# Rounding the gelu slices on ScalarE instead of VectorE

### What is the reference?

```python
# layer 0, behind the attention
hidden = out @ cproj_w + cproj_b + residual
y = layer_norm(hidden, ln2_w, ln2_b)
y = jax.nn.gelu(y @ fc_w + fc_b, approximate=True)
y = y @ proj_w + proj_b
return hidden + y
# layer 1, behind the attention
out = rmsnorm(attn_out @ out_w + out_b + residual, postnorm_w)
out = jax.nn.gelu(out @ mlp_w1 + mlp_b1) @ mlp_w2 + mlp_b2
return out + residual
```

### Which lines change?

The copy that rounds a gelu slice leaves VectorE's `gelu_parts` and becomes an `ACT.Copy` of ScalarE directly behind the two gelus of the slice, 32 in all. ScalarE takes over the wait for the buffer that it overwrites. VectorE keeps the subtraction and waits for the copy.

```diff
@@ scalar, gelu(j, i)
                 for f in range(2):
                     nc.scalar.activation(gelu_raw[:, i % 2, f, :], bank[:, f * T:f * T + T], ACT.Gelu_apprx_tanh,
                                          bias=col(layer(j), V_FCB, 2 * i + f)).then_inc(drained("H1", j, i) if f else gelu_done, 1)
+                wait_drained(act, "H1", j, i)
+                act.wait_ge(gelu_done, n + 1)
+                if n >= 2:
+                    wait_hid_used(act, n - 2)
+                nc.scalar.activation(hid_hi[:, i % 2], gelu_raw[:, i % 2], ACT.Copy).then_inc(hid_hi_done, 1)
@@ vector
             def gelu_parts(j, i):
-                wait_drained(dve, "H1", j, i)
                 n = SLICES * j + i
-                if n >= 2:
-                    wait_hid_used(dve, n - 2)
-                nc.vector.tensor_copy(hid_hi[:, i % 2], gelu_raw[:, i % 2]).then_inc(hid_hi_done, 1)
                 dve.wait_ge(hid_hi_done, n + 1)
                 nc.vector.tensor_tensor(hid_lo[:, i % 2], gelu_raw[:, i % 2], hid_hi[:, i % 2].bitcast(F32),
                                         ALU.subtract).then_inc(hid_split, 1)
```

### What did one profiled run look like?

The page is one execution under the profiler, slowest core; times in us unless marked ns, Lnnn a source line. Parts: engine busy times, 40 slices in busy tenths (PEclk is TensorE's granted clock), DMA queues, the critical chain, the costliest instruction groups (busy, mean ns, idle before and its releaser), DMA issues.

```text
span 332.6 us, 7002 instructions
## 1 busy us (share of the span) xinstructions
PE 281.6 (85%) x2640; PEld 250.8 (75%) x2640; DVE 225.2 (68%) x425; ACT 186.3 (56%) x355; POOL 111.5 (34%) x135
## 2 busy tenths in 40 slices
PE   0170973698989999999999999999999999999695
PEld 0070941695889889989986998769987799768584
DVE  4989596748647947765894459995798159734632
ACT  3049372436657856773857638786557733683231
POOL 6703020215025624640442404596442402310200
PEclk9997696759999999999999999999999999999999
DMA  6265126612473359258212651238203381000000
GB/s 208 80 212 142 52 61 187 137 32 51 98 168 133 82 117 259 75 125 218 57 36 63 170 118 34 65 99 230 56 1 94 75 218 33 3 33 2 2 32 32
DMA packets 18432, 32.33 MB, mean 97 GB/s; under 512 B 4824, under 2 KB 7520, under 8 KB 18400
## 3 DMA queue, kind: packets, MB, share of 16 engines
q1 hardware_dynamic: 16672, 29.14, 33.6%
q0 software_dynamic: 1728, 2.76, 3.2%
HBM read 10.19 MB, written 1.05 MB: 34 GB/s over the span
## 4 chain that ended last, share of the span: by engine, by line
PE 54%; DVE 18%; issue 8%; ACT 8%; SPq 6%; DMA 4%; POOL 2%; ACTq 0%; DVEq 0%; POOLq 0%
PE bank L379 22%; PE mlp_bank L379 10%; PE o_bank L503 7%; PE bank L469 6%; DVE neg_max L927 5%; PE bank L489 5%; SPq L288 4%; PE bank L416 3%; DVE x_norm L877 3%; ACT probs L731 2%; DVE w_lo L851 1%; PE bank L528 1%; DVE k_lo L913 1%; DMA q_stack<-q_hi 1%; DMA ident_sb<-ident 1%
## 5 line engine op out<-in xcount | busy, mean ns | idle before, releaser
L927 DVE TENSOR_REDUCE neg_max<-bank 128x2 f32<-128x512 f32 (+1 forms) x96 | 60.4, 683 | 16.4 <-PE bank L469 15.8
L751 ACT ACTIVATE gelu_raw<-bank,vec 128x256 f32<-128x256 f32 x64 | 27.0, 473 | 56.4 <-PE bank L379 55.9
L469 PE MATMUL bank<-k_stack,q_stack 97*128 97x128 f32 (+1 forms) x256 | 39.0, 300 | 9.4 <-DMA k_stack<-mask_bias 7.8
L469 PEld LDWEIGHTS bank<-k_stack,q_stack 97*128 97x128 f32 x256 | 35.2, 209 | 10.6 <-DVE q_stack L1024 8.0
L379 PE MATMUL mlp_bank<-w_hi,hid_hi 128*128 128x256 f32 x128 | 37.6, 294 | 3.1 <-DVE hid_lo L995 3.1
L489 PE MATMUL bank<-q_stack,k_stack 98*128 98x256 f32 x192 | 37.4, 307 | 1.8 <-DVE k_lo L913 1.0
L379 PE MATMUL bank<-y_hi,w_hi 128*128 128x256 f32 x128 | 37.4, 292 | 1.4 <-DVE y_lo L891 1.4
L731 ACT ACTIVATE probs<-bank 128x512 f32<-128x512 f32 x64 | 34.6, 613 | 6.1 <-PE bank L489 5.7
L503 PE MATMUL o_bank<-probs,v_ones 128*32 128x128 f32 x768 | 34.9, 282 | 2.8 <-ACT probs L731 2.0
L379 PE MATMUL bank<-y_hi,w_lo 128*128 128x256 f32 x128 | 36.2, 282 | 0.0
L379 PE MATMUL bank<-y_lo,w_hi 128*128 128x256 f32 x128 | 36.2, 282 | 0.0
(11 more groups left out here) (115 smaller groups left out, 723.9 us busy)
## 6 DMA issues: line engine op xcount, KB each, us to landing
q_stack<-q_hi SPq DMA_DIRECT2D x56, 128.0 KB, 3.3
w_raw<-weights SPq DMA_DIRECT2D x24, 256.0 KB, 3.9
k_stack<-k_hi SPq DMA_DIRECT2D x72, 64.0 KB, 2.3
q_stack<-q_lo SPq DMA_DIRECT2D x28, 128.0 KB, 3.5
ctx_raw<-ctxT SPq DMA_DIRECT2D x8, 256.0 KB, 2.8
k_stack<-k_lo SPq DMA_DIRECT2D x32, 64.0 KB
x_sb<-x SPq DMA_DIRECT2D x4, 256.0 KB, 3.0
k_stack<-k_hi POOLq DMA_DIRECT2D x16, 64.0 KB, 2.5
```

Of the source, the lines that this page charges most:

```text
L469: mm = pe.matmul(bank[:, at:at + n * P], q_stack[rows_, p, e, c, cols], k_stack[rows_, slots, p, c, cols], start=True, stop=True)
L751: nc.scalar.activation(gelu_raw[:, i % 2, f, :], bank[:, f * T:f * T + T], ACT.Gelu_apprx_tanh, bias=col(layer(j), V_FCB, 2 * i + f)).then ...
L927: nc.vector.tensor_reduce(neg_max[:, b, first:first + 2 * heads - 1:2], bank[:].rearrange("p (h n) -> p h n", h=heads), AX.X, ALU.max, neg ...
```

### What were the times without the change?

| | |
|---|---|
| time, median of 3 (range) | 334.02 us (333.81 to 339.62) |
| profiled execution: time, span | 334.6 us, 332.6 us |
| busy PE / DVE / ACT / POOL | 281.6 / 225.2 / 186.3 / 111.5 us |
| `gelu_raw` on ACT (L751), x64 | 27.0 us, mean 473 ns |
| `hid_hi` on DVE (L993), x32 | 17.2 us, mean 539 ns |
| `in_hi` on ACT (L672), x8, also 128x512 from SBUF to fp32r | 5.1 us, mean 632 ns |
| `hid_lo` on DVE (L995), x32, shortest/median/longest | 691/693/1111 ns |
| mean granted TensorE clock | 0.959 |

### Faster or slower?

Change in run time: +2.2%.

| | median | range | runs |
|---|---|---|---|
| before | 333.91 us | 330.41 to 339.62 | 4 |
| changed | 340.24 us | 338.43 to 341.60 | 4 |

The ratio is 1.022, with a 95% interval of 1.012 to 1.033: slower, though the interval doesn't say whether by more or less than 2%. Timed a second time, in five rounds, the same kernel had a median of 338.06 us beside 334.26 us, ratio 1.015 (1.004 to 1.027). The ratios leave out the slow runs, those over 1.5% above the fastest of their kernel, and the medians don't, so a ratio is not the quotient of the two medians.

What follows compares the result with a forecast made beforehand. TensorE was taken as the chain in most of a job, both VectorE and ScalarE between jobs 3, 4, 5 and the next. Terms of +0.3, +0.65, +0.4 and +0.1 us were summed to +1.4 us: 335.4 us, range 333.2 to 337.8.

Steps and rivals of the forecast that it cites:

- Three jobs: Between jobs 3, 4, 5 and the next: `in_hi` delayed about 0.5 us, VectorE gives back 0.34 to 0.44; net +0.3 us.
- Job 2: Weight loads of job 2, which crowd ScalarE, may add 0.1 us.
- The table load of job 6: Last job: the copy comes between gelu slice 1 of job 6 and the table load for the exponentials, +0.65 us.
- The last slices: Last MLP: slices 0 and 3 pay the difference of the two copies, 0.2 us each, +0.4 us.
- The other side: Score maxima on the chain: ScalarE's delays absorbed by waits, 0.44 us back in five jobs, about 332.5 us; no own chance.

### Why was the prediction wrong?

The prediction was 335.4 us, with a range up to 337.8; the changed kernel measured 340.24 us, and 338.06 us when timed again. The kernel before measured 333.91 and 334.26 us beside them. The direction was right and the size wrong. (A job is one of the 8 rounds of the kernel, on a pair of batches; the MLP of each has four gelu slices, 0 to 3.)

**Main cause.** From the first gelu to the end the traces show 3.2 us more, and about 2 us of them have one cause. ScalarE works its list in order, and the copy of slice 3 stands ahead of the rounded input of a later job (`in_hi`), which ScalarE makes with 0.19 us to spare. The copy takes 0.63 us, `in_hi` slips 0.51 us, and with it GpSimd's remainder, the hidden rows and the next job's scores. From job 2 to job 5 this cost 1.35 us, 0.45 us a job (117.96 against 116.61 us). With the copy issued behind `in_hi` instead of ahead of it, the same 32 copies on ScalarE, that stretch took 116.49 us. With ten copies back on VectorE (slice 3 of every job, slice 1 of job 6, slice 0 of job 7) and 22 left on ScalarE, it took 116.61 us, and from the first gelu to the end it took 246.4 us, against 246.2 before and 249.4 with the change. It is mainly the place in the list that costs, not the work.

The steps of the prediction, against the 3.2 us that the traces show behind the first gelu:

- **Three jobs, +0.1 us net each, from +0.5 on ScalarE and 0.34 to 0.44 given back by VectorE: this step failed.** The delay was right (0.51 us); the gift was 0.05 us. With VectorE's copy taken out of three of these places and made by nobody, three jobs became 0.14 us shorter, and VectorE stood idle 0.51 us for `k_hi`. In two of the three jobs the old copy was on the chain of waits of before, but a second path, keys on TensorE and then `k_hi` on ScalarE, ended right behind it. In the middle one VectorE already waited 0.63 us for `k_hi` before the change and the chain passed through `k_hi`, not through the copy, so the prediction counted a gift there that the chain of before didn't have. The step measured 1.35 us instead of 0.3. The chain shows one path and not how close the next one is.
- **Job 2, put down as +0.1 us for weight loads: too small, and the wrong cause.** Jobs 0 to 2 cost 0.78 us, and 0.63 us in a second trace of the changed kernel. ScalarE has slice 3 ahead of `in_hi` there too, but the prediction counted only the three jobs where `in_hi` was on the chain of before. In job 2 it came onto the chain by being delayed: TensorE stood idle 0.48 us before the queries until GpSimd had made the remainder of the input, and before the change it didn't wait there. From slice 3 of job 1 to slice 0 of job 2 it took 21.15 us, against 20.49 us before, and 20.31 us with the copy issued behind `in_hi`. Another 0.19 us lie between slices 0 and 3 of job 1 (9.77 against 9.58 us): slice 0 was on the chain, and its copy takes 0.63 us on ScalarE and 0.43 us on VectorE. The prediction put this difference only into the last MLP. The rest, -0.07 us, lies ahead of slice 0 of job 1, where two traces that run the same program up to there differ by 0.38 us (31.25 and 30.87 us), and is variation.
- **The table load of job 6, +0.65 us: right**, 0.63 us (21.49 against 20.86 us), and 0.04 us once that copy is back on VectorE.
- **The last slices, +0.4 us: too large**, 0.08 + 0.14 us (21.16 against 21.08 us from slice 2 of job 6 to the last gelu, and 7.25 against 7.11 from there to the end, where the spans are rounded to 0.1 us). Both copies cost their 0.2 us. But for slice 3 of job 6 VectorE's copy had taken 0.84 us and ScalarE's took 0.64 us, and this piece became 0.15 us shorter, which the prediction didn't have.
- **Not foreseen, 0.22 us** between jobs 5 and 6, by GpSimd; see the last section.
- **The other side, 332.5 us**, if ScalarE's delays were absorbed and 0.44 us came back in five jobs: neither happened, with 0.45 us lost and 0.05 us given back a job. Its terms don't give its number either: five times 0.44 us off 334.0 us is 331.8 us, and 332.5 us only with the 0.65 us of the table load added.

These sum to 0.78 + 1.35 + 0.22 + 0.63 + 0.08 + 0.14 = 3.2 us, where the forecast said 1.4 us (its terms add up to 1.45). On the 334.02 us of before that makes 337.2 us, inside the range. So the steps that failed explain 1.8 of the 4.8 us between 335.4 and the measured 340.24 us. The rest, up to the +6.3 us between the medians (+3.8 us when timed again), they don't explain, and which run falls on which side of the 337.8 us is in part luck. In the two traces of the changed kernel what differs from before beyond the 3.2 us lies ahead of the first moved copy, or in the stretch of job 6 where one of them has a lowered clock; the other runs have no trace.

In seven traces the first gelu started between 81.3 and 88.4 us, and in the changed kernel, run twice, at 88.0 and 81.3 us. Some runs also have a lower granted clock: of 13 runs of the kernel before, the three at 0.967 and 0.968 took 329.1 to 329.8 us, the three at 0.937 to 0.939 took 336.8 to 338.1 us. Compared near 0.959, the kernel before had 333.6 to 336.0 us, and the changed one 339.2 and 335.1 us. A straight line in the granted clock through all 39 runs of five kernels whose clock is known, with a step for each kernel, has 2.4 us for 0.01 of clock, and a step of 3.6 us (standard error 0.7) for the change. That agrees with the 3.2 us of the traces. With only those ten copies on ScalarE the step is 3.6 us (0.8), and with the 22 others 1.6 us (0.8): the same order as in the traces, though 1.6 us is more than their 0.2 us.

It doesn't agree everywhere. By the same line the kernel with the copy behind `in_hi` stands 2.9 us (error 1.0, four runs) over before, and its trace, from the first gelu to job 6, 0.3 us under it (196.86 against 197.16 us). So the gain of that order is shown in one trace and not in the times. Whether so small a change of order also makes a late start or a lowered clock likelier can't be told from these runs, and that stays open.

The Trainium skill, "Perfetto Trace Analysis", section "Optimizing Scalar/DVE Operations", says that offloading work from VectorE to ScalarE may make sense if VectorE is saturated. By busy shares VectorE was the fuller of the two (68% against 56%). But where VectorE was on the chain here, its relief was worth 0.05 us, so the saturation must be read from the stage and not from the span.

### What carries over to other kernels?

Before moving work to an engine with more idle time, look at what stands next in that engine's list and how long it had waited: 0.19 us of slack was all that a 0.63 us copy had here, and issued behind the next item it cost nothing in that stretch of the trace (116.49 against 116.61 us). A row on the chain of waits is worth only its distance to the second path, so look at what that engine would wait for next. Where plain times scatter by more than the effect, compare the same marks in both traces.

### What did the runs show of the hardware?

A small GpSimd instruction is held by a VectorE instruction that runs beside it. `rstd` (128x2, `pow`) took 0.69 us in the first of its 8 calls, with VectorE idle beside it, and 0.81 to 0.83 us in the 7 others, where VectorE made `hid_hi` at that moment:

```profile
274.89 0.43 DVE L993 CAST hid_hi<-gelu_raw 128x512 fp32r<-128x512 f32 x1
```

```profile
275.06 0.82 POOL L1131 TENSOR_TENSOR rstd<-spread,minus_half 128x2 f32<-128x2 f32 x1 [8.36 <-DVE spread L976]
```

After the change VectorE went straight to the subtraction, and those 7 took 1.06 to 1.09 us:

```profile
278.61 0.69 DVE L996 TENSOR_TENSOR hid_lo<-gelu_raw,hid_hi 128x512 fp32r<-128x512 f32 x1
279.91 0.35 DVE L990 TENSOR_SCALAR normed<-h_res,rstd 128x256 f32<-128x256 f32 x1 [0.61 <-POOL rstd L1132]
```

```profile
278.79 1.08 POOL L1132 TENSOR_TENSOR rstd<-spread,minus_half 128x2 f32<-128x2 f32 x1 [8.52 <-DVE spread L981]
```

In both, `rstd` ends 0.56 to 0.57 us behind the end of the VectorE instruction (275.88 - 275.32; 279.87 - 279.30). Removing 0.43 us of VectorE's work thus made `rstd` 0.26 us longer, and VectorE waits 0.61 us for it. Job 5 to 6 took 19.45 to 19.47 us in all four traces in which ScalarE makes slice 2's copy there, and 19.23 us in all three in which VectorE does. The Trainium skill, "SBUF — State Buffer", section "Who interferes with whom", says that the two engines share a pair of SBUF ports as an exclusive lock: a VectorE instruction with two SBUF inputs contends with a GpSimd instruction that reads SBUF, one in a 2-port mode (a cast can run in one) contends too, and whoever issues first has the pair for the whole instruction. The two ends above agree; in which mode the cast ran, no row here shows.

TensorE's clock can fall late. In three of seven traces the granted clock between 285 and 310 us was 0.93, 0.86 and 0.66, after 200 us at 1.00 (2.4 GHz) with TensorE busy 193 to 196 us of them; the other four had the same load and stayed at 1.00. In the trace with 0.66 the page's row has two slices at 5 tenths, which is the level of 1.2 GHz:

```profile
PEclk9997598669999999999999999999999999559999
```

The stretch of job 6 then took 22.90, 24.15 and 27.95 us, where the kernels of full clock had 20.84 to 21.49 us.
